# Two-expert tiles cut from one sorted list, with 27 one-expert passes added behind them, in a graph and mixture-of-experts kernel

### What does this kernel compute?

```python
xl = layernorm(x)
h = layernorm(xl) * gamma + beta
x = x + xl + relu((adj @ h) @ W_rel + b_rel + h @ W_root)

z = layernorm(x)                                    # stage B from here
scores, idx = top_k(z @ Wg.T + bg, 2)               # 8 experts
p = softmax(scores)                                 # over the two
ffn = 0
for e in range(8):
    hid = relu(z @ W1[e].T + b1[e])                 # 128 -> 512
    y = hid @ W2[e].T + b2[e]                       # 512 -> 128
    ffn += combine[:, e] * y                        # p where e was chosen, else 0
out = x + z + ffn
```

### What does the change do?

Rows are still sorted into 28 buckets, but the buckets stand in an order in which neighbours share one expert, and the sorted list is cut into exactly 128 tiles of 128 rows with no regard to the buckets' ends. A tile runs with the two experts of the bucket that holds its first row. VectorE works out the place in HBM of every row of a tile (`pick`, `pick_sum`, `pick_place`), and GpSimd gathers the tile's rows by an indirect DMA (`gather`) in place of the direct load; there are no fill rows. The weight of each of the two experts is formed by comparing it with the row's two choices (`choose`, `weigh_mix`), so a row gets nothing from an expert that it did not choose.

A tile that runs over a bucket's end lacks the one expert that the next bucket brings in. For each of the 27 bucket ends a pass with that one expert follows after the 128 tiles, over the tile at that end: `first_a` and `second_a` only, and a scatter that adds to the output in HBM (`add_y`). Rows that need nothing from a pass are sent to 512 spare rows behind the output. The 27 passes' rows are gathered apart, two in every three steps, during the last 40 tiles. Passes with one expert stand together in seven groups, so that each group's weights are loaded once, into two buffers of their own; passes that can touch the same row stand at least four apart. The steps of the last 40 tiles and of the passes are unrolled. Between the stages the two small TensorE products and the fill stores give way to prefix sums on VectorE and one TensorE product that spreads the tiles' experts to all partitions.

```diff
+    PAIR = [(0, 1), (3, 1), (4, 1), (5, 1), (2, 1), (6, 1), (7, 1), (7, 5), (6, 5), (6, 7),
+            (6, 0), (7, 0), (5, 0), (5, 3), (5, 4), (5, 2), (7, 2), (7, 4), (7, 3), (6, 3),
+            (6, 2), (6, 4), (0, 4), (3, 4), (2, 4), (2, 0), (2, 3), (0, 3)]
     PAIRS = len(PAIR)
-    CAP = T + P
-    ROWS = PAIRS * CAP + P
-    TILES = T // P + PAIRS - 1
-    HALVES = 2
-    META_ID, META_GAP, META_FIRST, META_R, META_S = range(P, P + 5)
-    ROW = P + 8
+    assert len({frozenset(p) for p in PAIR}) == E * (E - 1) // 2 == PAIRS
+    assert all((p[0] == q[0]) != (p[1] == q[1]) for p, q in zip(PAIR, PAIR[1:]))
+    NEW = [None] + [q[0] if p[0] != q[0] else q[1] for p, q in zip(PAIR, PAIR[1:])]
+    LAST = [next((m for m in range(n, PAIRS) if NEW[n] not in PAIR[m]), PAIRS) if n else 0 for n in range(PAIRS)]
+    EXTRA = [27, 25, 22, 10, 1, 18, 26, 23, 13, 20, 15, 4, 24, 7, 3, 12, 11, 16, 6, 9, 21, 14, 2, 17, 5, 8, 19]
+    assert sorted(EXTRA) == list(range(1, PAIRS))
+    assert all(abs(EXTRA.index(n) - EXTRA.index(m)) >= 4 for n in range(1, PAIRS) for m in range(n + 1, LAST[n]))
+    GROUP_OF = [0]
+    for n, m in zip(EXTRA, EXTRA[1:]):
+        GROUP_OF.append(GROUP_OF[-1] + (NEW[n] != NEW[m]))
+    EXTRA_GROUPS = GROUP_OF[-1] + 1
+    CAP = T
+    ROWS = PAIRS * CAP
+    TILES = T // P
+    STEPS = TILES + PAIRS - 1
+    META_ID, META_GAP, META_BEST, META_NEXT, META_R, META_S = range(P, P + 6)
+    ROW = P + 6
...
+        AHEAD = 40
+        def ahead(t, c):
+            if not isinstance(t, int):
+                return []
+            return [i for i in range(len(EXTRA)) if TILES - AHEAD + 3 * i // 2 == ROUND * t + c]
         def run_b(eng, step):
-            pipeline(eng, step, B_FULL, TILES - 4, 5)
+            pipeline(eng, step, B_FULL, TILES - AHEAD, STEPS - TILES + AHEAD + 1)
+        def extra(t, c):
+            i = ROUND * t + c - TILES if isinstance(t, int) else -1
+            return EXTRA[i] if 0 <= i < len(EXTRA) else None
+        def rows_of(t, c):
+            i = ROUND * t + c - TILES if isinstance(t, int) else -1
+            return xx[:, i, :] if i >= 0 else xin[:, c % RING, :]
+        def rows_wait(eng, t, c):
+            i = ROUND * t + c - TILES if isinstance(t, int) else -1
+            if i >= 0:
+                eng.wait_ge(xx_loaded[i % RING], 16 * (i // RING + 1))
+            else:
+                eng.wait_ge(xin_loaded[c % RING], 16 * uses(t, c, RING))
+        def group_use(t, c):
+            g = GROUP_OF[ROUND * t + c - TILES]
+            return g % 2, g // 2 + 1
...
+            def load_extra(g):
+                p, n = g % 2, GROUP_OF.index(g)
+                e = NEW[EXTRA[n]]
+                if g >= 2:
+                    done = TILES + max(i for i in range(len(EXTRA)) if GROUP_OF[i] == g - 2) + 1
+                    sp.wait_ge(ha_ready, done)
+                sp.dma_start(w1x[p][:, :], w1b[e]).then_inc(w1x_loaded[p], 16)
+                if g >= 2:
+                    sp.wait_ge(ya_done, done)
+                    sp.wait_ge(skip_ready, done)
+                sp.dma_start(w2x[p][:, :], w2b[e]).then_inc(w2x_loaded[p], 16)
...
+                if first:
                     load_w1a(t, c + 2, a, new_a)
-                if runs(t, c, -1, TILES):
+                if second:
                     load_w2a(t, c + 1, a2, new_a2)
                     load_w2b(t, c + 1, b2, new_b2)
-                if runs(t, c, -2, TILES):
+                if first:
                     load_w1b(t, c + 2, b, new_b)
-            def rows_are_there():
-                sp.wait_ge(fill_stored, 16 * (PAIRS + 1))
-                for r in range(RING):
-                    sp.wait_ge(scattered[r], 16 * GB * (GROUPS // RING))
-            for i in range(-4, 0):
+                if isinstance(t, int) and c in (TILES - 8, TILES - 7):
+                    load_extra(c - TILES + 8)
+                if extra(t, c) is not None and c + 1 < STEPS and GROUP_OF[c + 1 - TILES] != GROUP_OF[c - TILES]:
+                    g = GROUP_OF[c + 1 - TILES] + 1
+                    if g < EXTRA_GROUPS:
+                        load_extra(g)
+            for i in range(-2, 0):
                 step_b(0, i)
             run_b(sp, step_b)
...
+            def gather(t, c):
+                s, r = num(t, c), c % RING
+                pool.wait_ge(place_in_ready, s + 1)
+                if not isinstance(s, int) or s >= RING:
+                    pool.wait_ge(stored[r], 16 * (uses(t, c, RING) - 1))
+                apart(pool)
+                pool.indirect_dma_start(
+                    out=xin[:, r, :].bitcast(I32), out_offset=None, in_=routed,
+                    in_offset=bass.IndirectOffsetOnAxis(ap=place_in[:, r:r + 1], axis=0)).then_inc(xin_loaded[r], 16)
+            def gather_x(i):
+                n, r = EXTRA[i], i % RING
+                pool.wait_ge(place_x_ready, 1)
+                at_least(pool, xx_loaded[r], 16 * (i // RING))
+                apart(pool)
+                pool.indirect_dma_start(
+                    out=xx[:, i, :].bitcast(I32), out_offset=None, in_=routed,
+                    in_offset=bass.IndirectOffsetOnAxis(ap=place_x[:, n:n + 1], axis=0)).then_inc(xx_loaded[r], 16)
+            def scatter_y(t, c):
+                s, r, q = num(t, c), c % RING, c % 4
+                pool.wait_ge(y_ready, s + 1)
+                apart(pool)
+                pool.indirect_dma_start(
+                    out=out, out_offset=bass.IndirectOffsetOnAxis(ap=xin[:, r, META_ID:META_ID + 1].bitcast(I32), axis=0),
+                    in_=y_s[:, q, :], in_offset=None).then_inc(stored[r], 16)
+            def add_y(c):
+                r, q = c % RING, c % 4
+                if c == TILES:
+                    for i in range(RING):
+                        pool.wait_ge(stored[i], 16 * (TILES // RING))
+                pool.wait_ge(id_x_ready, c - TILES + 1)
+                pool.wait_ge(y_ready, c + 1)
+                apart(pool)
+                pool.indirect_dma_start(
+                    out=out, out_offset=bass.IndirectOffsetOnAxis(ap=id_x[:, q:q + 1], axis=0),
+                    in_=y_s[:, q, :], in_offset=None, compute_op=ALU.add,
+                    bounds_check=T + SPARE - 1).then_inc(stored[r], 16)
             def step_b(t, c):
                 if runs(t, c, 1, TILES):
-                    s, r, q = num(t, c - 1), (c - 1) % RING, (c - 1) % 4
-                    pool.wait_ge(y_ready, s + 1)
-                    apart(pool)
-                    pool.indirect_dma_start(
-                        out=out, out_offset=bass.IndirectOffsetOnAxis(ap=xin[:, r, META_ID:META_ID + 1].bitcast(I32), axis=0),
-                        in_=y_s[:, q, :], in_offset=None, bounds_check=T - 1, oob_is_err=False).then_inc(stored[r], 16)
+                    scatter_y(t, c - 1)
+                elif extra(t, c - 1) is not None:
+                    add_y(c - 1)
+                if runs(t, c, -4, TILES):
+                    gather(t, c + 4)
+                for i in ahead(t, c):
+                    gather_x(i)
+            for r in range(RING):
+                pool.wait_ge(scattered[r], 16 * GB * (GROUPS // RING))
+            for s in range(4):
+                gather(0, s)
...
+                if extra(t, c) is not None and runs(t, c, -1, STEPS):
+                    xT_out(t, c + 1)
+                if runs(t, c, 0, STEPS):
                     relu_a(t, c)
-                if runs(t, c, -1, TILES):
+                if extra(t, c) is None and runs(t, c, -1, STEPS):
                     xT_out(t, c + 1)
...
+            def pick(t, c):
+                s, r = num(t, c), c % RING
+                at = row_f[:, s:s + 1] if isinstance(s, int) else row_f[:, bass.ds(s, 1)]
+                nc.vector.scalar_tensor_tensor(out=passed[:, r, :], in0=cum, scalar=at, in1=delta[:, :],
+                                               op0=ALU.is_le, op1=ALU.mult).then_inc(passed_ready, 1)
+            def pick_sum(t, c):
+                s, r = num(t, c), c % RING
+                dve.wait_ge(passed_ready, s + 1)
+                nc.vector.tensor_reduce(shift[:, r:r + 1], passed[:, r, :], X, ALU.add).then_inc(shift_ready, 1)
+            def pick_place(t, c):
+                s, r = num(t, c), c % RING
+                at = row_f[:, s:s + 1] if isinstance(s, int) else row_f[:, bass.ds(s, 1)]
+                dve.wait_ge(shift_ready, s + 1)
+                nc.vector.tensor_tensor(place_in[:, r:r + 1], shift[:, r:r + 1], at, ALU.add).then_inc(place_in_ready, 1)
...
+            def choose(t, c):
+                s, q = num(t, c), c % 4
+                n = extra(t, c)
+                meta = rows_of(t, c)[:, META_BEST:META_NEXT + 1]
+                rows_wait(dve, t, c)
+                at_least(dve, mixed_ready, s - 3)
+                if n is not None:
+                    nc.vector.tensor_scalar(chosen[:, q, 0, :], meta, float(NEW[n]), None,
+                                            ALU.is_equal).then_inc(chosen_ready, 1)
```

(175 more changed lines are left out.)

275 lines of the change are left out of this document (123 added, 152 removed).

### Where does the old version spend its time?

The page is one execution under the profiler, slowest core; times in us unless marked ns, Lnnn a source line. Parts: engine busy times, 40 slices in busy tenths (PEclk is TensorE's granted clock), DMA queues, the critical chain, the costliest instruction groups (busy, mean ns, idle before and its releaser), DMA issues.

```text
span 805.2 us, 26444 instructions
## 1 busy us (share of the span) xinstructions
PE 748.2 (93%) x6674; PEld 736.2 (91%) x6689; DVE 592.5 (74%) x3492; ACT 457.8 (57%) x1476; POOL 292.7 (36%) x384
## 2 busy tenths in 40 slices
PE   4999898996199999999999999999999999999996
PEld 3899798995199999999999999999999999999996
DVE  5898998998067777777777777776776776767775
ACT  5999897992055554545455554545554545455452
POOL 4177776777312222222222222222222222222222
PEclk9999999997599999999999999999999999999999
DMA  5354454422633331332542223127337553164100
GB/s 146 113 156 146 137 145 135 154 83 68 174 108 93 95 98 34 93 95 73 173 112 78 50 80 80 49 80 212 106 93 208 151 177 94 37 209 137 41 17 2
DMA packets 65929, 87.24 MB, mean 108 GB/s; under 512 B 12461, under 2 KB 36409, under 8 KB 65888
## 3 DMA queue, kind: packets, MB, share of 16 engines
q1 hardware_dynamic: 54240, 68.23, 30.7%
q0 software_dynamic: 9056, 17.33, 6.2%
q10 hardware_dynamic: 2592, 1.25, 0.5%
HBM read 211.26 MB, written 21.09 MB: 289 GB/s over the span
## 4 chain that ended last, share of the span: by engine, by line
PE 73%; DVE 13%; issue 5%; POOL 2%; ACT 2%; ACTq 2%; DMA 1%; SPq 1%; POOLq 0%; DVEq 0%
PE bank L1077 17%; PE bank L1060 17%; PE bank L1068 17%; PE bank L1086 17%; POOL routed_rows L487 2%; PE bank L1052 2%; DVE ystat L658 2%; DVE xstat L643 2%; DVE which L737 2%; DVE rows_s L707 1%; ACTq L584 1%; DVE top L730 1%; ACT n_s L530 1%; ACT xl_s L538 1%; DVE mv L665 1%
## 5 line engine op out<-in xcount | busy, mean ns | idle before, releaser
L504 POOL DMA_INDIRECT out_rows<-y_s,xin x155 | 152.3, 982 | 437.1 <-DVE y_s L912 390.1
L920 DVE TENSOR_SCALAR h_b<-bank,w1b 128x128 f32<-128x128 f32 x620 | 174.6, 344 | 46.1 <-PE bank L1068 46.1
L604 ACT ACTIVATE h_a<-bank,w1a 128x128 f32<-128x128 f32 x620 | 177.4, 369 | 14.0 <-PE bank L1060 10.9
L597 ACT ACTIVATE powers<-gaps 128x2 f32<-128x2 f32 x155 | 31.5, 203 | 266.8 <-DVE gaps L865 266.8
L1060 PE MATMUL bank<-xT,w1a 128*128 128x128 f32 x1240 | 164.8, 276 | 3.4 <-DMA w1a<-in_w 3.4
L1077 PE MATMUL bank<-w2a,h_a 128*128 128x128 f32 x1240 | 165.3, 276 | 2.4 <-issue 2.3
L1068 PE MATMUL bank<-xT,w1b 128*128 128x128 f32 x1240 | 164.6, 276 | 0.0
L1086 PE MATMUL bank<-w2b,h_b 128*128 128x128 f32 x1240 | 164.0, 275 | 0.3 <-DVE h_b L920 0.3
L1060 PEld LDWEIGHTS bank<-xT,w1a 128*128 128x128 f32 x1240 | 151.9, 193 | 3.6 <-issue 3.6
L1077 PEld LDWEIGHTS bank<-w2a,h_a 128*128 128x128 f32 x1240 | 151.7, 193 | 3.6 <-issue 3.5
L1086 PEld LDWEIGHTS bank<-w2b,h_b 128*128 128x128 f32 x1240 | 150.9, 192 | 0.7 <-DVE h_b L920 0.5
(11 more groups left out here) (130 smaller groups left out, 884.9 us busy)
## 6 DMA issues: line engine op xcount, KB each, us to landing
w2a<-in_w SPq DMA_DIRECT2D x155, 320.0 KB
w2b<-in_w SPq DMA_DIRECT2D x155, 320.0 KB
w1a<-in_w SPq DMA_DIRECT2D x155, 258.0 KB
w1b<-in_w SPq DMA_DIRECT2D x155, 258.0 KB
xin<-routed_rows SPq DMA_DIRECT2D x155, 68.0 KB
x_in<-in_x SPq DMA_DIRECT2D x32, 256.0 KB
adj_in<-in_adj SPq DMA_DIRECT2D x32, 256.0 KB
out_rows<-y_s,xin POOLq DMA_INDIRECT x155, 2.3
```

What stands on the lines that cost most here:

```text
L504: pool.indirect_dma_start(out=out, out_offset=bass.IndirectOffsetOnAxis(ap=xin[:, r, META_ID:META_ID + 1].bitcast(I32), axis=0), in_=y_s[: ...
L604: last = nc.scalar.activation(h_a[:, p, k * P:(k + 1) * P], ps_ha[p][:, k * P:(k + 1) * P], ACT.Relu, bias=w1a[p][:, H + k:H + k + 1])
L920: last = nc.vector.tensor_scalar(h_b[:, p, k * P:(k + 1) * P], ps_hb[p][:, k * P:(k + 1) * P], w1b_s[p][:, H + k:H + k + 1], 0.0, ALU.add, ...
```

### What were the times without the change?

| what | before |
|---|---|
| median of three runs | 808.19 us |
| the profiled execution's own time | 807.07 us |
| span of its profile | 805.2 us |
| TensorE busy | 748.2 us (93%) |
| VectorE busy | 592.5 us (74%) |
| ScalarE busy | 457.8 us (57%) |
| GpSimd busy | 292.7 us (36%) |
| chain that ended last, by engine | TensorE 73%, VectorE 13% |

### Did it help?

Run time went down by 4.6%.

The changed kernel takes 772.08 us, the median of four runs (770.23 to 772.54), against 808.41 us before. The ratio is 0.9544, with a 95% interval of 0.9529 to 0.9558: 36.3 us faster. The forecast was 765 us with a range of 757 to 780.

What follows compares the result with a forecast made beforehand. TensorE was taken to bound the stage that the change acts on. From 808.2 us, 44 came off for tiles replaced by passes and 1 between the stages, and 2 were added at the end: 765 us, range 757 to 780.

Steps and rivals of the forecast that it cites:

- 27 tiles at 3.68 us go, 27 passes at 2.05 us come: 44 us saved: Stage B: 27 full tiles worth 99.4 us give way to 27 one-expert passes worth 55.4 us, saving 44 us.
- an allowance for ScalarE: In a pass: ScalarE's 1.90 us binds as much as TensorE's 1.89; 2.05 us allowed for waits between the two.
- The adding scatters and the change to passes cost 2 us at the end: End of the kernel: accumulating scatters and the change from tiles to passes should cost about 2 us.
- what used the upper part of the range: In the passes: slow accumulating scatters hold back the pass four later, taking the time towards 780 us.
- The 128 tiles should keep their 3.68 us: Stage B's tiles: 3.68 us each stays, despite VectorE's added small operations and GpSimd's second indirect DMA.
- The reason given: In the tiles: VectorE adds about 0.5 us to 2.66; GpSimd has room for a second indirect DMA of about 1 us.
- the strongest way to the other side: Late gathers or VectorE's dependent operations lengthen each of 128 tiles by 0.4 us, giving 816 us; chance of slower 0.04.
- Between the stages about 1 us is gained: Between the stages: weights load ahead of the rows, gathers cost slightly more than direct loads, about 1 us gained.

### Why was the prediction right, and where its 7 us of error came from?

**The main cause.** The kernel is 36.3 us faster because 27 full two-expert tiles, which TensorE worked through at 3.70 us each, gave way to 27 one-expert passes that cost about half. Taken out of the old kernel, the 27 tiles are worth 100.7 us of span (805.2 to 704.5). Taken out of the new kernel, the 27 passes are worth 56.1 us (768.3 to 712.2). What is left between them, the two kernels with 128 tiles and nothing behind, 704.5 and 712.2 us, is what the new way to fetch and weigh the tiles costs with the end that goes with it: 7.7 us. Of these, 4.0 lie in the tiles and 0.9 at their start; 2.8 lie behind VectorE's last result, and their cause is open. The sum is -100.7 + 7.7 + 56.1 = -36.9 us, the difference of the spans.

**"27 tiles at 3.68 us go, 27 passes at 2.05 us come: 44 us saved".** Right, and a little cautious. The pass was costed at two products and a transpose, 1.89 us, plus an allowance for ScalarE. It ran at 1.89 us when steady and at 1.96 us on the mean; the 26 last steps fell from 96.51 to 51.02 us. ScalarE was expected to bind as much as TensorE. From 710 to 750 us it was busy for 36.79 of 40 us and TensorE for 39.62, so TensorE set the pace and most of the allowance was not used.

**"The adding scatters and the change to passes cost 2 us at the end".** Right in size: the stretch behind the last first product grew by 1.2 us (12.21 to 13.41), and the step from tiles to passes took 2.43 us instead of 1.89, 1.7 us together. An adding scatter occupies GpSimd for 1.56 us and the next follows 0.30 us later, so it runs at 1.86 us, just under the passes' 1.89. Once one has slipped, the others can hardly catch up: the last result is ready at 759.2 us, the last scatter starts at 762.02. With plain scatters of 0.98 us in the passes the end followed the last first product after 10.43 us instead of 13.41. Such scatters were also to be what used the upper part of the range, by holding back the pass four later. Against plain ones they cost 4.1 us, 3.0 of them at the end; the 7 us above the forecast came mainly from the tiles.

**A line of the chain is not a price.** For the stretch from 690 us on, the chain of waits puts most on the adding scatters' flight:

```profile
by line: DMA out_rows<-y_s,id_x 42.5%; PE bank L1299 8.6%; PE bank L1322 8.1%; issue 5.9%; PE bank L1331 5.7%; DVE y_s L1134 5.2%; PE bank L1307 4.6%; POOLq L63 2.4%; POOL out_rows L614 2.0%; DVE mixed L1082 1.4%; PE bank L1285 1.1%; DVE to
```

These 42.5% of 78.3 us are 33 us. With the addition taken away, VectorE's waits for this flight fell from 9.2 to 0.7 us, and yet the 26 steps of the passes took only 1.1 us less and the end 3.0 us less. TensorE's own 1.89 us stand right behind the flight: VectorE's wait for the scatter of four passes before mostly uses up time in which it would wait for the product.

**"The 128 tiles should keep their 3.68 us".** This is the step that failed. The tiles took 6.2 us more (476.96 to 483.18). The reason given, that VectorE and GpSimd have room by their busy time, was true and did not settle it. VectorE's added operations cost about what was forecast (in 174 us it was busy for 146.77 us instead of 126.14, 0.44 us a tile) and did not bind: with the same operations the tiles came back to their old pace once the gather was put ahead of the scatter in GpSimd's order. What counted was when a gather is issued. The rows of tile c + 4 are named four tiles ahead, but in GpSimd's order their gather stands behind the scatter of tile c - 1, which waits for the result of that tile. So ScalarE waits for the rows, 1.6 us on the mean, and little room is left before TensorE has to wait too. An ordinary tile and the one behind it, timeline:

```profile
427.76 1.01 POOL L584 DMA_INDIRECT xin<-routed_rows,place_in  x1 [0.31 <-issue]
...
428.95 0.35 DVE L1138 SCALAR_TENSOR_TENSOR y_s<-bank,weight,half_y 128x128 f32<-128x128 f32 x1
...
430.83 0.49 ACT L711 ACTIVATE yn<-xin 128x128 f32<-128x128 f32 x1 [1.54 <-DMA xin<-routed_rows,place_in]
...
431.32 1.12 ACT L726 ACTIVATE h_a<-bank,w1a 128x128 f32<-128x128 f32 x4
...
432.56 0.98 POOL L601 DMA_INDIRECT out_rows<-y_s,xin  x1 [3.79 <-DVE place_in L974]
...
432.98 1.06 PE L1322 MATMUL bank<-w2a,h_a 128*128 128x128 f32 x8
...
433.85 0.96 POOL L584 DMA_INDIRECT xin<-routed_rows,place_in  x1 [0.30 <-issue]
...
437.64 0.49 ACT L711 ACTIVATE yn<-xin 128x128 f32<-128x128 f32 x1 [5.04 <-DMA xin<-routed_rows,place_in]
...
439.31 1.16 PE L1322 MATMUL bank<-w2a,h_a 128*128 128x128 f32 x8 [2.48 <-ACT h_a L726]
```

The gather of 427.76 is used at 430.83, 3.1 us later. In ScalarE's order the normalisation and the exponential of later tiles stand ahead of the first layer's ReLU and push it to 431.32; it ends at 432.44, and TensorE takes its result at 432.98. That leaves 0.5 us of room. Then the result of a tile is ready at 429.30, but the scatter starts only at 432.56 (usual is 0.85 us after the result), the gather behind it at 433.85, its rows are used at 437.64, and TensorE stands idle for 2.48 us. The same happened once more: a scatter started 2.92 us after its result, at 602.39, and TensorE stood idle for 1.97 us at 608.97. These two make up 4.5 of the 5.2 us for which TensorE waited for ScalarE in the tiles. Why GpSimd started late is not settled. In the kernel before, one scatter of the 155 started as late, 3.46 us after its result (650.08), and the steps around it kept their 3.69 us: no load stood behind it in GpSimd's order.

The second way to be late is a slow landing, timeline (SPq are the issues of the weight loads):

```profile
548.03 0.33 SPq L424 DMA_DIRECT2D w1b<-in_w  x1
...
548.34 0.96 POOL L584 DMA_INDIRECT xin<-routed_rows,place_in  x1 [0.30 <-issue]
...
549.60 0.33 SPq L418 DMA_DIRECT2D w1a<-in_w  x1
...
553.40 0.49 ACT L711 ACTIVATE yn<-xin 128x128 f32<-128x128 f32 x1 [3.89 <-DMA xin<-routed_rows,place_in]
...
555.06 1.16 PE L1322 MATMUL bank<-w2a,h_a 128*128 128x128 f32 x8 [0.36 <-ACT h_a L726]
```

This gather was issued on time and its rows were used 5.1 us later, while SyncE issued loads of weights; that the loads slowed it is not shown. TensorE lost 0.36 us to it, after it had waited 0.73 us for the weights themselves at 552.57.

With only the gather and the scatter turned round in GpSimd's order, so that each gather is issued one tile sooner, the tiles took 476.95 us, as before the change, and the kernel 765.5 us instead of 772.1. That shows the cause. There too GpSimd stood idle for 2.54 us before one gather (431.02), where 0.30 is usual, but TensorE did not wait for it.

The forecast had named late gathers as the strongest way to the other side, as 0.4 us in each of the 128 tiles, 51 us in all. The mechanism was this one, but TensorE had to wait in only four tiles, and the tiles lost 6.2 us.

The Trainium skill, page "Perfetto Trace Analysis", section "DMA Instruction — SWDGE (GPSIMD)", says that the profiler's end of such an instruction is the end of making the descriptors and not of moving the data. The trace agrees: the first gather's bar is 0.99 us long, and its rows are used 2.58 us after its start.

**"Between the stages about 1 us is gained".** The sign was wrong: the first product came 1.2 us later. It starts at 220.69 to 221.54 us in all four profiles with the changed stage A, at 219.52 and 220.52 in the two with the old one. The weights did load ahead (the wait of 3.36 us for them was gone), but the last scatter of stage A started 2.24 us later, and the gather took 0.73 us longer to bring its rows than a direct load. Two scatters stretched by 0.7 and 0.5 us (next section) make up half of the later end. The rest is no more than what profiles of one kernel differ by: the last scatter of the old stage A started at 210.46 us in the full kernel's profile and at 211.85 us in that with only 128 tiles.

**Sum.** Start +1.2 instead of -1, tiles +6.2 instead of 0, passes and end -44.3 instead of -42: -36.9 instead of -43 us of span. The gain on the passes, 2.3 us more than forecast, hid part of the 8.4 us that the start and the tiles missed.

### What carries over to other kernels?

When a load moves from a free queue into an engine's instruction order, count its lead not in tiles but from the wait that stands ahead of it in that order to the moment its data is used. If little room is left, place the load ahead of the instruction that waits: here, with 0.5 us left, that was worth 5.0 us of span (768.3 to 763.3). And before believing a wait in the chain, ask what stands right behind it: 42.5% of the last stretch, 33 us, was put on a flight whose shortening was worth 1.1 us in the pace of 27 passes and 3.0 us behind them.

### What did the runs show of the hardware?

An indirect scatter that adds to rows in HBM occupied GpSimd for 1.56 us, a plain one of the same 128 rows of 512 bytes for 0.98 us; the profile's medians to landing are 3.3 us (first line) and 2.6 us (second):

```profile
DMA to landing us min/median/max: 3.2/3.3/3.6
```

```profile
DMA to landing us min/median/max: 2.2/2.6/3.9
```

Two scatters of stage A, mostly 0.96 us long, were stretched to 1.66 and 1.46 us where VectorE worked on 784 elements a partition from two tensors in SBUF; beside a reduction of one such tensor it stayed at 0.96 us. Timeline:

```profile
203.79 0.97 DVE L1011 TENSOR_TENSOR inside<-start_f,sums 128x784 f32<-128x784 f32 x1
203.93 1.66 POOL L566 DMA_INDIRECT routed_rows<-rows_s,place_i  x1 [0.30 <-DMA routed_rows<-rows_s,place_i]
204.80 0.98 DVE L1014 TENSOR_TENSOR inside_e<-inside,steps_f 128x784 f32<-128x784 f32 x1
...
205.81 0.97 DVE L1016 TENSOR_REDUCE main_e<-inside_e 128x28 f32<-128x784 f32 x1
205.89 0.96 POOL L566 DMA_INDIRECT routed_rows<-rows_s,place_i  x1 [0.30 <-issue]
...
206.81 0.97 DVE L1014 TENSOR_TENSOR inside_e<-inside,steps_f 128x784 f32<-128x784 f32 x1
...
207.16 1.46 POOL L566 DMA_INDIRECT routed_rows<-rows_s,place_i  x1 [0.31 <-issue]
```

Both were started while such an operation ran. A third such operation began at 211.91 us, 0.47 us after a scatter had started, and that scatter took 0.95 us. The other three runs of the changed kernel's stage A show the same two, 1.66 and 1.45 or 1.46 us. In the kernel before, an operation on 448 elements from two tensors came at 199.15 us, 0.08 us after a scatter had started, and that scatter took 0.96 us. The Trainium skill, page "SBUF — State Buffer", section "SBUF: two separate sides", says that VectorE and GpSimd share a pair of SBUF ports as an exclusive lock, and that a VectorE operation with two SBUF inputs takes it against a GpSimd operation that reads SBUF, whichever starts first keeping it. The trace agrees in these rows: 0.7 and 0.5 us of stretch where VectorE had started first, and none where the scatter had. No run moved this arithmetic, so the cause is argued and not shown.
